# Expert tiles of 128 slots instead of 256 in a vision transformer with a mixture of experts

**Profiler page.** One profiled execution on the slowest core, in us unless ns is written; L12 is line 12 of the kernel. 1 busy time (PEld: TensorE's weight loads), 2 busy tenths in 40 slices (PEclk: granted clock), 3 DMA queues, 4 the chain that ended last, 5 costly groups with the idle time before them and its releaser, 6 DMA issues.

```text
span 995.4 us, 20342 instructions
## 1 busy us (share of the span) xinstructions
PE 734.9 (74%) x6196; PEld 635.6 (64%) x6197; DVE 491.5 (49%) x1158; ACT 389.5 (39%) x891; POOL 382.9 (38%) x612
## 2 busy tenths in 40 slices
PE   5789999999996999999998665000299999992000
PEld 4787878888775888888886455000188988882000
DVE  2244677777765566767764567300045454541210
ACT  0004666576652576766755344000143333330000
POOL 1331444545444232333324964486423333432000
PEclk9898999999997999999997955555599999997555
DMA  5477002202020002022000000121211111200221
GB/s 168 132 219 154 1 1 64 64 0 64 3 62 1 1 0 64 0 64 62 2 7 20 0 0 0 27 53 44 60 45 55 46 49 50 59 21 29 63 66 61
DMA packets 43226, 46.76 MB, mean 47 GB/s; under 512 B 8017, under 2 KB 37338, under 8 KB 43199
## 3 DMA queue, kind: packets, MB, share of 16 engines
q1 hardware_dynamic: 35071, 39.00, 13.9%
q0 software_dynamic: 8128, 7.41, 2.8%
HBM read 32.01 MB, written 15.89 MB: 48 GB/s over the span
## 4 chain that ended last, share of the span: by engine, by line
PE 58%; POOL 10%; DVE 8%; issue 8%; SPq 6%; DMA 5%; POOLq 1%; ACT 1%; DVEq 0%; ACTq 0%
PE psum L521 9%; PE psum L384 9%; PE psum L372 8%; PE psum L534 8%; SPq L307 5%; PE psum L354 5%; PE psum L356 5%; POOL slots L1218 4%; PE psum L396 3%; PE psum L325 3%; POOL ptbuf L1155 3%; PE psum L398 2%; DMA embbuf<-in_x 2%; PE psum L361 1%; PE psum L362 1%
## 5 line engine op out<-in xcount | busy, mean ns | idle before, releaser
L1155 POOL TENSOR_TENSOR ptbuf<-pt,ptbuf 111x444 f16<-111x444 f32 x132 | 134.8, 1047 | 161.3 <-ACT ptbuf L1020 161.3
L384 PE MATMUL psum<-qxbuf,ktbuf 128*111 128x444 f32 x264 | 115.4, 576 | 2.5 <-DVE qxbuf L690 2.4
L372 PE MATMUL psum<-ktbuf,qxbuf 128*111 128x111 f32 x1056 | 113.8, 266 | 0.0
L989 ACT COPY qxbuf<-psum 32x333 f32<-32x333 f32 x176 | 75.4, 428 | 93.5 <-PE psum L356 92.0
L372 PEld LDWEIGHTS psum<-ktbuf,qxbuf 128*111 128x111 f32 x1056 | 110.4, 183 | 0.8 <-issue 0.7
L1230 POOL DMA_INDIRECT ymoe<-wqka,dest x52 | 62.4, 1199 | 113.0 <-DVE wqka L931 105.1
L354 PE MATMUL psum<-xt_a,wqka 128*128 128x111 f32 x528 | 103.0, 277 | 1.3 <-DVE xt_b L679 0.8
L356 PE MATMUL psum<-xt_b,wqkb 68*128 68x111 f32 x528 | 103.0, 277 | 0.0
L1144 POOL TENSOR_SCALAR vareps<-meanvar 111x1 f32<-111x1 f32 x88 | 21.5, 244 | 172.9 <-DVE meanvar L606 172.7
L354 PEld LDWEIGHTS psum<-xt_a,wqka 128*128 128x128 f32 x528 | 80.9, 193 | 2.0 <-DVE xt_b L679 1.2
L1019 ACT ACTIVATE pt<-psum 111x444 f32<-111x444 f32 x132 | 72.4, 548 | 23.0 <-PE psum L384 23.0
(11 more groups left out here) (162 smaller groups left out, 1667.4 us busy)
## 6 DMA issues: line engine op xcount, KB each, us to landing
embbuf<-in_x SPq DMA_DIRECT2D x11, 666.0 KB, 4.1
slots<-w1ah SPq DMA_DIRECT2D x1, 5044.0 KB, 25.5
embbuf<-in_w SPq DMA_DIRECT2D x24, 192.0 KB
embbuf<-in_w SPq DMA_DIRECT2D x8, 576.0 KB
embbuf<-in_w SPq DMA_DIRECT2D x8, 384.0 KB
ptbuf<-slots SPq DMA_DIRECT2D x13, 194.0 KB
ktbuf<-slots SPq DMA_DIRECT2D x13, 194.0 KB
rows<-ymoe SPq DMA_DIRECT2D x4, 499.5 KB
```

The costliest lines, as they stand in the source:

```text
L372: last = nc.tensor.matmul(s_ps[0:TT, m, i * TT:(i + 1) * TT], qx[:, p, m, i, :], kt[:, p, m, :], start=True, stop=True)
L384: nc.tensor.matmul(s_ps[0:TT, m, 0:SH * TT], kt[:, p, m, :], qx[:, p, m, :, :].rearrange("p i t -> p (i t)"), start=True, stop=True).then_ ...
L989: last = A.copy(qx[i * SLOT:(i + 1) * SLOT, p, :, i, :], q_ps[i * SLOT:(i + 1) * SLOT, 0:MT * TT].rearrange("p (m t) -> p m t", t=TT))
L1155: pool.tensor_tensor(pt_low[:, m * SH:(m + 1) * SH, :].rearrange("p h t -> p (h t)"), pt32[:, m, :], pt_high[:, m * SH:(m + 1) * SH, :].re ...
```

**Old kernel.**

| | before |
|---|---|
| median of 3 runs | 994.46 us (993.42 to 995.27) |
| the profiled execution | 997.51 us |
| its span in the profile | 995.4 us |
| PE busy | 734.9 us, 74% |
| DVE busy | 491.5 us, 49% |
| ACT busy | 389.5 us, 39% |
| POOL busy | 382.9 us, 38% |
| PE busy from 725 to 850 us | 125.0 us |

**Reference program.**

```python
def _moe_mlp(xn, gate_w, w1, b1, w2, b2):      # xn: 2368 x 192
    logits = xn @ gate_w
    top_logits, top_idx = jax.lax.top_k(logits, 2)
    top_gates = jax.nn.softmax(top_logits, axis=-1)
    gates = jnp.zeros((T, 8)).at[jnp.arange(T)[:, None], top_idx].set(top_gates)
    h = jax.nn.gelu(jnp.einsum('td,edh->teh', xn, w1) + b1, approximate=False)   # 192 -> 768
    y = jnp.einsum('teh,ehd->ted', h, w2) + b2                                    # 768 -> 192
    return jnp.einsum('ted,te->td', y, gates)
```

**Patch.**

`SUB`, the number of 128-slot parts in a tile, goes from 2 to 1. With it `ST` goes from 256 to 128, the number of tiles `NS` from 26 to 44 and the slots `NS * ST` from 6,656 to 5,632. The 30 first-layer matmuls of a tile have 128 columns each, and the second layer has 18 matmuls a tile in place of 36. A tile's hidden values take 768 elements of PSUM on each partition and not 1,536, so the views of PSUM cover two banks instead of three.

```diff
-SUB = 2
+SUB = 1
 ST = SUB * P
 NS = (2 * IMAGES * TOK + EXPERTS * (ST - 1)) // ST
 NSLOT = NS * ST
...
             def ps_h(p):
-                return psum[:, 3 * p:3 * p + 3, :].rearrange("p b n -> p (b n)")
+                return psum[:, 3 * p:3 * p + 2, :].rearrange("p b n -> p (b n)")
...
-                A.activation(h32, psum[:, 3 * p:3 * p + 3, :].rearrange("p b n -> p (b n)"), ACT.Gelu,
+                A.activation(h32, psum[:, 3 * p:3 * p + 2, :].rearrange("p b n -> p (b n)")[:, 0:HC * ST], ACT.Gelu,
                              scale=1.0 / (XS * W1S)).then_inc(gelu, 1)
```

**Outcome.** The kernel now needs 10.0% more time.

| | before | after |
|---|---|---|
| median | 994.31 us (10 runs) | 1,094.97 us (10 runs) |
| ratio | | 1.1003, 95% interval 1.0973 to 1.1033 |
| span of the profiled execution | 995.4 us | 1,092.0 us |
| experts, first first-layer matmul to the end of the last bias | 717.94 to 903.51 us | 713.61 to 1,001.39 us |
| one tile, steady | 6.98 us | 6.58 us |

The whole loss lies in the expert stage: it takes 287.8 us where it took 185.6 us, 102.2 us more. It begins 4.3 us earlier and what follows it is 1.3 us shorter, which leaves 96.6 us, the difference of the spans.

The account below looks back on a forecast made before the run. The prediction took TensorE to bound the expert stage: 44 tiles of 3.71 us make 163 us against 181.5 us before, 18 us less, and the ends give some 2 us more. From 994.31 us that gave 975 us, range 966 to 993.

Parts of the forecast that it names:

- TensorE sets the pace, and what it does falls: Expert stage: TensorE, busy for all of a 50 us stretch, sets the pace; less padding takes 18 us off its work.
- A narrow tile takes 3.71 us: Expert stage: TensorE needs 3.71 us for a 128-slot tile where 256 slots took 6.98, so 163 us for 44 tiles.
- The strongest way to the other side: First layer: address operations and weight loads no longer hide, 4.36 us a tile, kernel about 1,003 us; slower had chance 0.12.
- break-even of 71 ns a matmul: First layer of a 128-slot tile: cost per matmul near which the change would neither gain nor lose, against 58 ns assumed.
- The other engines stay behind: Expert stage: the other engines' work per tile also falls by nearly half, so they stay behind TensorE.
- The ends give 2 us: Ends of the expert stage: less to fill the pipeline with and one scatter fewer behind the last tile, some 2 us gained.
- The low clock costs only at the start: First matmuls of the expert stage: slow at the low clock, 5.54 us for 30, losing the same time as before.

**Why the prediction was wrong.**

The forecast was 975 us, from 966 to 993, with 0.84 for faster; measured were 1,095 us, 10% slower. The main cause: a tile costs TensorE's sequencer about the same whether it has 256 slots or 128, and the change made 44 tiles of 26. The sequencer works out two table look-ups and, ahead of most weight loads, an address. The 24 address operations of one first layer take it 2.8 us with 256 columns and 2.8 us with 128, and a tile of 128 slots takes it 6.58 us in all. With the addresses fixed (every tile uses expert 0) and nothing else changed, the same kernel took 970.2 us, and a tile 3.65 us. So 125 of its 1,095 us are the sequencer's.

- *TensorE sets the pace, and what it does falls.* This is the step that failed. It was read from a stage where TensorE was busy for 50 of 50 us. That row is true, and with fixed addresses the old kernel stayed at 994.0 us. But a second limit lay right under it: when each look-up of the old kernel was made twice, it took 1,027.2 us, 1.30 us more a tile, and the sequencer's own records before the change show pauses of about 0.5 us in a tile of 6.98 us. The tile could fall from 6.98 us to 6.58 us only, while the number of tiles rose by 69%: 44 times 6.58 us is 289.5 us where 26 times 6.98 us was 181.5.
- *A narrow tile takes 3.71 us: 1.75 for the first layer at 58 ns a matmul, 1.49, 0.19 and 0.28 for the rest.* As the array's own work this was right: with fixed addresses 1.70, 1.49, 0.18 and 0.27 us. The Trainium skill, "TensorE: Matmul & The Clock Gate", section "Back-to-back issue gap", puts a sustained stream of weight load and matmul at 128 columns at about 81 ns a matmul; the run with fixed addresses measures 57 ns, and the measurement decides.
- *The strongest way to the other side: the sequencer's address operations no longer hide, 0.87 us a tile, a matmul costs 80 ns, 1,003 us.* The mechanism was the right one and was given too little, in chance and in size. A first-layer matmul took 98 ns. The operations were added up by their recorded 32 and 46 ns, but in the traces before and after the change alike one starts every 0.12 us: 24 of them take 2.8 us, not 0.87. That is less than the 3.30 us of a wide first layer, so it was hidden, and more than the 1.70 us of a narrow one. With the first layer alone at fixed addresses the kernel took 1,003.1 us, so this part costs 2.15 us a tile. And the two table look-ups, each with a read of 0.3 us and register operations around it, were not in the sum at all; without them the kernel took 1,022.4 us, 1.51 us less a tile. The two prices overlap and can't be added. (The break-even of 71 ns a matmul is a small slip: by the forecast's own terms it lies at 72 ns, or at 74 with the 2 us of the ends.)
- *The other engines stay behind.* Right: VectorE was busy for 14.88 and ScalarE for 11.03 of 50 us.
- *The ends give 2 us.* They gave 5.6 us. The stage began 4.3 us earlier and what follows it was 1.3 us shorter. Of the 4.3, some 2.9 us were there already when the last scattered rows had landed (709.20 us for 712.08), ahead of the experts; what gave them stays open.
- *The low clock costs only at the start.* It came back several times in the expert stage, unforeseen, and cost next to nothing: four tiles with a slow stretch in them took 26.37 us, the four behind them at full clock 26.28. With 24 of 30 first-layer matmuls cut to 64 columns the kernel took 1,095.3 us; a first layer at full clock still took 2.89 us.

The signs that were there: rows of the sequencer's own operations in the trace before. Only those of one line had been summed, and by their recorded length. Their first and last starts, 810.5 and 813.3 us, already gave the 2.8 us. The Trainium skill, "Advanced Engine Details and Errata", section "Sequencer Loop", says that the sequencer pushes an engine's instructions into a queue and carries out control instructions itself. The traces agree as far as they show it: the look-ups leave no gap in the old kernel, where the sequencer has sent longer matmuls ahead of them, and gaps of 0.5 to 0.8 us in the new one.

**What to carry to other kernels.**

An engine that is busy all the time can have a sequencer under it that is nearly full as well, and the profile's busy times don't show it. Before a loop body is cut in half and run more often, sum what doesn't shrink with it: table look-ups, register operations, waits, of all its lines. Take their price from the time between one start and the next, not from the recorded length, and check it by a run in which they are made twice, or by one in which they are gone. If look-ups and address arithmetic could be made once per expert, or two narrow tiles shared them, the narrow tile could be worth up to the 2.5% that the run with fixed addresses shows; that was not built.

**What the runs showed of the hardware.**

- A matmul of 128 columns with a weight load of its own costs 57 ns at full clock, although the load is recorded at about 98 ns.
- A register operation of TensorE's sequencer recorded at 32 or 46 ns takes it 0.12 us, start to start (24 in 2.8 us, with 256 columns and with 128). In the narrow kernel, weight loads with one between them start 0.11 us apart; without it, in the run with fixed addresses, 0.055 us.
- A table look-up on TensorE's sequencer costs about 0.75 us when it is exposed (1.51 us for two), of which the read of the table is 0.3 us.
- Where the sequencer sets the pace, short stretches at half clock cost next to nothing: four tiles took 26.37 us at a granted clock of 0.87 and 26.28 at 1.00.
